# Hardware loops of the transform, the filter and the expert layers written out

**Profiler page.** One profiled execution on the slowest core, in us unless ns is written; L12 is line 12 of the kernel. 1 busy time (PEld: TensorE's weight loads), 2 busy tenths in 40 slices (PEclk: granted clock), 3 DMA queues, 4 the chain that ended last, 5 costly groups with the idle time before them and its releaser, 6 DMA issues. The chain is left out here.

```text
span 2443.4 us, 49445 instructions
## 1 busy us (share of the span) xinstructions
PE 2167.6 (89%) x15501; PEld 1026.0 (42%) x15501; DVE 1805.8 (74%) x5650; ACT 1285.6 (53%) x2651; POOL 645.4 (26%) x700
## 2 busy tenths in 40 slices
PE   5466799859999984999999999999999985999998
PEld 4455557625555541233333333333333332555554
DVE  6899436567888865877777777777777736888875
ACT  6655245323333321777777777777777762333332
POOL 3433112113334332221111222221121101343433
PEclk8788899979999995999999999999999996999999
DMA  7000000020000001111111111111111101000000
GB/s 214 1 0 0 0 1 1 30 107 0 0 0 0 0 2 40 45 42 38 45 42 46 46 45 44 41 42 39 45 41 46 46 2 36 26 17 26 17 26 26
DMA packets 87015, 77.22 MB, mean 32 GB/s; under 512 B 32446, under 2 KB 77214, under 8 KB 86190
## 3 DMA queue, kind: packets, MB, share of 16 engines
q1 hardware_dynamic: 86838, 75.00, 10.3%
HBM read 49.21 MB, written 25.73 MB: 31 GB/s over the span
## 5 line engine op out<-in xcount | busy, mean ns | idle before, releaser
L1307 DVE CUSTOM_DVE_ANT_0 b_biased<-b_s_ps,b_bias_tab 128x512 bf16<-128x512 f32 x1024 | 666.0, 688 | 212.8 <-PE b_s_ps L1439 190.9
L1211 ACT ACTIVATE b_probsT<-b_t_ps,b_s_unscale 128x512 f32<-128x512 f32 x1024 | 646.1, 683 | 244.5 <-PE b_t_ps L1459 238.5
L1725 ACT ACTIVATE part_f<-experts__f,gscaled_f 128x256 f32<-128x256 f32 x512 | 214.6, 470 | 447.1 <-PE experts__f L1953 447.1
L1953 PE MATMUL experts__f<-w_hi_f,xT_hi_f 128*128 128x512 f16 x1024 | 391.1, 382 | 0.0
L1953 PE MATMUL experts__f<-w_lo_f,xT_hi_f 128*128 128x512 f16 x1024 | 391.1, 382 | 0.0
L1953 PE MATMUL experts__f<-w_hi_f,xT_lo_f 128*128 128x512 f16 x1024 | 390.9, 382 | 0.0
L1680 POOL TENSOR_TENSOR pair_f<-part_f 128x512 f32<-128x512 f32 x128 | 168.0, 1313 | 453.7 <-ACT part_f L1725 453.7
L1476 PE MATMUL b_o_ps<-b_probsT,b_v_sb 128*32 128x512 f32 x2048 | 272.8, 604 | 15.8 <-DVE b_o_tok L1338 13.7
L1150 POOL TENSOR_TENSOR b_parts<-b_xn,b_zero 128x512 f16<-128x512 f32 x64 | 67.1, 1049 | 819.1 <-ACT b_xn L1195 660.6
L1832 DVE SCALAR_TENSOR_TENSOR acc_f<-experts__f,gscaled_f,acc_f 128x256 f32<-128x256 f32 x384 | 185.8, 484 | 103.3 <-PE experts__f L1953 91.7
L1439 PE MATMUL b_s_ps<-b_k_stacks,b_q_stacks 48*128 48x512 f16 x1024 | 203.0, 393 | 32.6 <-DMA b_k_stacks<-b_probsT 22.0
(11 more groups left out here) (203 smaller groups left out, 3305.1 us busy)
## 6 DMA issues: line engine op xcount, KB each, us to landing
b_q_stacks<-b_q_parts SPq DMA_DIRECT2D x384, 32.0 KB, 1.8
b_k_stacks<-b_k_parts SPq DMA_DIRECT2D x384, 32.0 KB, 1.8
xres<-in_x_dram SPq DMA_DIRECT2D x16, 512.0 KB, 4.2
b_q_parts<-b_parts SPq DMA_DIRECT2D x32, 256.0 KB, 2.0
b_k_parts<-b_parts SPq DMA_DIRECT2D x32, 256.0 KB, 2.0
out_dram<-xres SPq DMA_DIRECT2D x16, 512.0 KB, 2.9
b_bias_tab<-b_ext SPq DMA_DIRECT2D x1, 4352.0 KB, 13.9
w_f<-in_few_dram SPq DMA_DIRECT2D x2, 2048.0 KB
```

Of the source, the lines that this page charges most:

```text
L1211: act.activation(probsT[:, kt, 2 * hp + e, :], bank(t_ps, e, t)[:, :], ACT.Exp, scale=s_unscale[:, 0:1]).then_inc(exp_done, 1)
L1307: dve.tensor_tensor_reduce(out=biased[:, t % 2, e, :], in0=bank(s_ps, e, t)[:, :], in1=bias_tab[:, window * S:(window + 1) * S], scale=1.0 ...
L1725: act.activation(part[:, j % 2, e - 4, :], main[n][:, h * D:(h + 1) * D], ACT.Copy, scale=gscaled[:, par, j, e:e + 1]).then_inc(scalar_fre ...
L1953: ins = pe.matmul(main[n][:, :], xs[:, par, j, k, :], ws[:, k, n * 512:(n + 1) * 512], start=(m == 0), stop=(m == 3 * KD - 1))
```

**Timings so far.**

- time, median of 3 runs: 2448.47 us (2447.01 to 2449.97)
- the profiled execution's own time: 2445.14 us
- its span: 2443.4 us
- instructions in the span: 49445
- TensorE busy: 2167.6 us (89%)
- VectorE busy: 1805.8 us (74%)
- ScalarE busy: 1285.6 us (53%)
- GpSimd busy: 645.4 us (26%)
- DMA queues of kind instruction: 94 packets with 1.54 MB and 83 with 0.68 MB

**Task.**

```python
def reference(x, ...):                      # x: 16 batches x 512 tokens x 256
    x = x + attn_a(layernorm(x), ...)       # spectral layer: rfft of chunks of 64 tokens;
                                            # low bins: attention; high bins: 7-tap filter, gelu, mixing, gate; irfft
    x = x + ffn(layernorm(x), ...)          # 8 experts, top 2 by gate
    x = x + attn_b(layernorm(x), ...)       # 16 heads of 16, relative position bias
    x = x + ffn(layernorm(x), ...)          # the same experts again
    return x

def ffn(x, gate_w, gate_b, expert_w, expert_b):
    logits = jnp.einsum('bsd,ed->bse', x, gate_w) + gate_b
    topv, topi = jax.lax.top_k(logits, 2)
    keep = jax.nn.one_hot(topi, 8, dtype=jnp.float32).sum(axis=-2)
    gate_score = jax.nn.softmax(jnp.where(keep > 0, logits, -jnp.inf), axis=-1)
    expert_out = jnp.einsum('bsd,edo->bseo', x, expert_w) + expert_b
    return jnp.einsum('bseo,bse->bso', expert_out, gate_score)
```

**Modification.** The three hardware loops become loops of the program that writes the kernel, so every batch and group has instructions of its own, with constant counts and addresses. The order of the work on each engine stays. Two loops of the DMA queue's stream (loading x, storing the output) stay hardware loops.

```diff
@@ transform
-            with eng.Fori(1, B // 2 - 1) as i:
+            for i in range(1, B // 2 - 1):
                 group(i, 0, False)
                 group(i, 1, False)
@@ filter
-            with eng.Fori(1, B // 2 - 1) as m:
-                for par in range(2):
-                    slot(m * 2 + par, None, par)
+            for i in range(2, B - 2):
+                slot(i, i, i % 2)
@@ expert layers
-            with eng.Fori(0, NG // 2 - 1) as i:
+            for i in range(NG // 2 - 1):
                 group(i * 2, 0, 2)
                 group(i * 2 + 1, 1, 2)
```

**After the run.** Change in run time: +0.15%.

| | before | after |
|---|---|---|
| median of 20 runs each | 2447.1 us | 2450.66 us |
| lowest to highest | 2442.63 to 2450.05 us | 2449.26 to 2455.16 us |
| profiled execution, its span | 2445.14 us, 2443.4 us | 2450.64 us, 2448.8 us |
| instructions in the span | 49445 | 45813 |
| TensorE busy | 2167.6 us | 2174.1 us |

The ratio is 1.0015 with a 95% interval of 1.0009 to 1.0022: the written-out kernel is 2.2 to 5.4 us slower (the interval times 2447.1), some 3.6 us by the medians. The change took 3632 register, branch and semaphore instructions net out of the span (the counts of the engines' own instructions are the same on both pages, TensorE's 15501 and VectorE's 5650 among them), and the time rose.

The account below looks back on a forecast made before the run. TensorE paces the expert layers, the statistics, rstd and normalisation round the transform, VectorE the filter. Gains of 0 us in the expert layers and 0 to 2 us elsewhere, about 1 us in all, gave 2447 us, range 2441 to 2454.

Parts of the forecast that it names:

- the fetching of the longer program: Expert layers: fetching might hold up TensorE by 0.25 us in each of 28 groups, 7 us, giving 2455 us.
- no gap on VectorE at two handovers, so nothing is to be gained: Filter: VectorE goes from adds to next taps without a gap, one handover a branch; with the transform 0 to 2 us.
- the filter's clock could move a few us either way: Filter: a shift in its clock could make the time a few us longer or shorter.
- the loop is not visible in the pace: Transform: normalisations start every 4.86 us with or without a branch; gain with the filter 0 to 2 us.
- the branch costs TensorE nothing: Expert layers: TensorE is busy for all 48.00 us across a branch back, so removing it gives 0 us.

**Why the forecast missed the direction.**

The forecast was 2447 us and no change, with 68% on a time within 0.2% and 15% on a larger loss; measured were 2450.66 us and a ratio of 1.0015 (1.0009 to 1.0022). The size lies within 0.2%, but it is a loss that the measurement tells from nothing. That 2450.66 us lies inside the stated range of 2441 to 2454 us is luck: no term of the sum, 0 us for the expert layers and a gain of 0 to 2 us for the rest, was a loss, and the one way to a slower kernel that it priced, the fetching of the longer program, did not come.

The main cause is the filter. With only the filter's loop written out the kernel took 2450.21 us, 1.0016 (1.0007 to 1.0025) of the time before; with the same text but two waits ordered so that its handovers are as slow as in the loop, 2447.70 us, 1.0001 (0.9991 to 1.0010). The two handovers, from ScalarE's gelu to TensorE's mixing matmuls and from TensorE's turn of the tile to ScalarE's copy, are 0.08 us quicker each without the loop's register arithmetic. With the loop, three batches take 34.14 us, in step with the rise and fall of TensorE's granted clock, which repeats every 34.13 us. The written-out batches at full clock take 9.85 instead of 10.00 us, drop out of that step, and rounds of two batches with 43% of the time at half clock, instead of 30%, are put in. Where that was worst, every five batches held one: 11.61 us a batch against 11.38. Had all of the last 13 steps gone at that pace, it would be 13 x 0.23 = 3.0 us, an estimate, beside the 3.9 us (1.7 to 6.1) measured with the filter alone written out. Over all timed runs the mean granted clock of the kernel fell from 0.9479 to 0.9462 with the filter alone written out, and with the two waits set back it was 0.9474 beside 0.9477. With the clock held up by matmuls that nobody reads, the filter took 173.11 us with the loop and 173.13 us written out.

Three things stay open. The size rests on the timed runs and not on single profiles, which differ as much among kernels with the same filter: it took 183.04, 184.63 and 185.97 us in three kernels that kept its loop, 184.66 and 187.70 us in two with it written out, and 183.01 and 184.31 us in two with it written out and the two waits set back. Some of the loss may lie outside the filter: the whole change with the two waits set back took 2448.84 us, 1.0009 (1.0000 to 1.0018), and with the clock of the filter held the two kernels were 1.9 us apart; the transform's 0.7 to 0.9 us, below, is a part of that at most. And what decides inside the chip when the clock rises, and so why a round of three batches in 34.05 us breaks where one of 34.14 us holds, is not known.

**Filter: "no gap on VectorE at two handovers, so nothing is to be gained".** This is the step that failed. The reading was true and is true after, but it looked at one engine. VectorE is indeed nearly filled, busy for 88.92 of the 90.00 us from 160 to 250 us before; but the 0.7 us in which it waited for another engine were all for TensorE, 0.17 us of them at one of the two handovers that the forecast read, and the batches on ScalarE came in steps of 10.00, 12.67 and 11.47 us. The pace came from the ring of ScalarE and TensorE at a changing clock: in the batch whose gelu starts at 197.59 us, as ScalarE's products end (195.33 + 2.36 = 197.69), VectorE's last tap had ended 3.85 us before (193.74). The forecast said in a sentence that the filter's clock could move a few us either way, and left it out of the sum.

**Transform: "the loop is not visible in the pace".** It was, in batches that were not compared. Two batches of the loop were set against each other, both 4.86 us; the written-out batches at the stage's start stood in the same trace, VectorE's timeline before:

```profile
13.30 1.38 DVE L224 TENSOR_SCALAR t_xn<-xres,t_mv,t_rstd 128x256 f32<-128x256 f32 x4
...
18.27 1.38 DVE L224 TENSOR_SCALAR t_xn<-xres,t_mv,t_rstd 128x256 f32<-128x256 f32 x4
```

That is 4.97 us: what the change would make of the others. The cost is 0.1 us a batch: the first instruction of the normalisation, the shift, waits for GpSimd's rstd, and written out this wait, the last of three, moved into an instruction of its own ahead of the shift. With the transform's loop alone written out and this wait put first, a batch took 4.87 us instead of 4.96, and the last normalisation started 1.31 us sooner than with the old order. Two steps of the loop took 5.06 us instead of 4.86, not for a branch but because VectorE's copy waited 1.2 us for TensorE at a granted clock of 0.50. In the time of the whole kernel the transform's part is not resolved: alone written out, it gave 1.0001 (0.9992 to 1.0010).

**Expert layers: "the branch costs TensorE nothing".** Right. It is busy for 48.00 of 48.00 us before and after, and the written-out kernel's lag stayed at 4.68 us through the first expert layer.

**The longer program as the way to a slower kernel, at 7 us.** It did not come. The instruction queues moved 2.92 MB instead of 2.22, and no stretch of the expert layers lost time by it. In the first expert layer (510 to 905 us) they moved 8 packets with the loop, which is seven times through its text, and 32 written out; no stall of TensorE showed at the branch in the stretch of the earlier trace rows, 48.00 us of 48.00 busy, and writing the layer out bought nothing.

**What to carry to other kernels.**

Here the loop's register arithmetic cost time where it carried the wait that ended last, 0.08 us at each of two handovers of the filter, and none showed where that wait stood on the instruction itself (4.86 us a batch of the transform with the loop, 4.86 to 4.87 us without). So look at the instruction that ends each wait and at which of several waits it carries: the order in which they are written moved a handover by 0.06 to 0.1 us here, as much as the loop's arithmetic did. Where a trace holds both forms, batches in the loop and batches written out, compare these first. Where TensorE's granted clock changes within a stage, follow the batches of a quicker step over a whole round of the clock before counting it as a gain: here 9.85 us instead of 10.00 us at full clock went with 11.61 us a batch instead of 11.38 us where it was worst. Ask whether the clock can be held instead; holding it took the filter from 183.04 to 173.11 us.

**What the runs showed that was not expected.**

- Seven matmuls a batch that nobody reads, put where TensorE idled 3.46 us for the gelu, held its granted clock at 1.00 from 110.32 us to the filter's end and took the kernel before from 2446.95 to 2434.42 us (0.9946, 0.9933 to 0.9960); the filter's 183.04 us became 173.11. The mean clock in the filter was 0.84 before and 0.97 with the waits filled.
- Several waits ahead of one instruction are not alike: at the transform's shift in the written-out form the first one stands on the instruction, the others in a semaphore instruction ahead of it (52.91 to 52.96 us). There rstd, which comes last, cost 0.13 us from its end to the shift (52.88 to 53.01 us); with its wait on the shift itself it cost 0.03 us, in the loop (52.39 to 52.42 us) as in the written-out form with that wait put first.
- A pattern of batches and clock can hold exactly: 34.14 us for three batches, 34.13 us for the clock, from the products at 149.66 us to those at 252.13 us.
- The same tap takes VectorE 0.44 to 0.45 us or about twice that. In the kernel before, 71 of the filter's 288 taps took over 0.6 us, and every one of them overlaps an add of GpSimd in the trace, whose spans on GpSimd are rough; with the filter alone written out there were 82 such taps, with the added matmuls 55. What makes them long was not tested.
